# Moving four of sixteen outer products of an RWKV scan from VectorE to GpSimd, and reordering TensorE around them

## The chip, the cores and the metric

The kernel runs on all 8 NeuronCores of one Trainium2 chip. Each core computes one of 8 batch rows by itself; the cores exchange nothing. The metric is device time in microseconds of the slowest core. Of three runs of the kernel before, the median is 170.51 us (170.34 to 170.86).

## The reference

Two blocks run one after the other on a sequence of 100 tokens with 512 channels. The first is a cross attention with an MLP (its state sequence is the context). The second is an RWKV block with 32 heads of 16 channels, whose time mixing is a recurrence over the tokens:

```python
def step(s, inp):
    k_l, v_l, w_l, r_l = inp
    a = k_l[..., :, None] * v_l[..., None, :]
    out = jnp.einsum('bhs,bhst->bht', r_l, faaaa * a + s)
    s_new = a + w_l[..., None] * s
    return (s_new, out)
...
y = ((y - gm) * jax.lax.rsqrt(gv + EPS)).reshape(B, L, C) * gn_w + gn_b
x = x + y * g @ Wo.T
```

Here `r`, `k`, `v` are projections (Wr, Wk, Wv) of a token mixed with its predecessor, `g` is the SiLU of the same with Wg, `w` a decay. A feed-forward part with sigmoid and squared ReLU ends the block. Everything is fp32.

## The kernel before

Every engine has a program of its own, written out by hand in order; semaphores tie them together. Each engine runs its list strictly in that order, so a wait holds all that stands behind it. The attention, the MLP, the layer norm and the mixing take the first 111 us and are not touched. The stage of the change is the scan, from about 111 to 140 us, and what follows (group norm, Wo, the feed-forward part) runs to 168.5 us.

Channels lie on 128 partitions in KT = 4 column groups, tokens along the free dimension, so a tile of all 512 channels by 100 tokens has 128x400 elements. The state of each head has 16 columns, one for each value channel t (RS = 16). For each column t the kernel does this:

- **spread(t)** (TensorE, L635, L648): two matmuls with the selection matrix `pick` copy value channel t of each head to the partitions of its keys, into one of three PSUM banks `VB_BANKS` in turn (5, 6, 2). A bank is free again when the outer product that read it is done (L646).
- **outer(t)** (VectorE, L1161): that tile times `k32`, written to `Z[:, t]`, one token later.
- **scan(t)** (VectorE, L1166): `tensor_tensor_scan` over `Z[:, t]` with the decay in PSUM bank 7.
- **product(t)** (GpSimd, L1284 to L1288, for t below 15; VectorE, L1189, for t = 15): `Z[:, t]` times `r32`, the receptance.
- **collect(t)** (TensorE, L652, L662): a matmul with 32 output partitions that sums over the keys into the `Y_BANK`.

On VectorE the order is outer(t + 1), scan(t), with `interpolate(GATE)` behind scan(4), the product `rk` behind scan(8) and the bonus behind scan(13). On GpSimd the products follow each other; ahead of product 5 it makes the gate's mixed input, `mix(GATE)` (L1273 to L1275), which waits for `interpolate(GATE)`. GpSimd's products wait for `r32`, ScalarE's copy of the finished Wr projection (L935). GpSimd does not read PSUM here; VectorE and ScalarE do.

TensorE fills the time between spreads with other work that is due: the Wr projection (4 tiles of 8 recorded matmuls, L611), `mix_product(GATE)` (L594), which feeds `interpolate(GATE)`, and the Wg projection, whose first tile waits for `mix(GATE)` (`xf_pool`, L603). Its order is written out from L675 to L711. ScalarE's list in this stage is: copy `k32` (L930), four copies scaled by the bonus (`ku_done`, L932), copy `r32` (L935), and the gate's Silu when Wg is complete (L938). `project_gate_bias` (L665) starts the Wo product with the gate's part.

Of the kernel before, what the change touches and what calls it, by code (L numbers as in the profile page):

```python
# [6 lines left out]
B, T, C = 8, 100, 512  # L7
# [3 lines left out]
KT = C // P  # L11
# [75 lines left out]
def xattn_rwkv_kernel(nc, d, out):  # L87
    from contextlib import ExitStack

    with ExitStack() as ctx:  # L90
# [128 lines left out]
        v2 = pair("v_values", KT, T)  # L219
        pick = rounded("pick", RS, P)  # L220
# [47 lines left out]
        VB_BANKS = [5, 6, 2]  # L268
        W_BANK = 7
        Y_BANK, RK_BANK, CENTER_BANKS, GNVAR_BANK, GNSTD_BANKS = 3, 1, (2, 6), 7, (5, 1)  # L270
# [4 lines left out]
        BY_POOL = [t for t in range(RS) if t not in BY_VECTOR]  # L275

# [3 lines left out]
        def sems(*names):  # L280
# [38 lines left out]
            "v_kept", "v_rounded", "v_rest", "k_kept", "r_kept", "pick_ready")  # L319
        vb_full, a_done, scan_done, p_pool, p_dve, y_full, ku_done, rk_done, rk_full, bonus_done = sems(  # L320
# [44 lines left out]
        def _(pe):  # L365
# [269 lines left out]
            def spread(t):  # L635
# [6 lines left out]
                if t == 2:  # L642

                    pe.wait_ge(ku_done, KT)
                if t >= len(VB_BANKS):
                    pe.wait_ge(a_done, t - len(VB_BANKS) + 1)  # L646
# [5 lines left out]
            def collect(t):  # L652

                if t == 0:

                    pe.wait_ge(lerp_done, LERP_ORDER.index(KEY) + 1)
# [20 lines left out]
            project(REC, "Wr", (0, 1))  # L677
            spread(2)
            project(REC, "Wr", (2,))
            spread(3)  # L680
            project(REC, "Wr", (3,))
            spread(4)
            mix_product(GATE)
            spread(5)
            spread(6)
            spread(7)
            spread(8)
            collect(0)
            spread(9)
            collect(1)  # L690
            spread(10)
            for m in range(KT):
                project(GATE, "Wg", (m,))
                spread(11 + m)
# [23 lines left out]
            keep_warm(2, 3, ident)  # L718
# [5 lines left out]
            keep_warm(2, 3, ident)  # L724
# [7 lines left out]
            keep_warm(1, 3, ident)  # L732
# [40 lines left out]
        def _(act):  # L773
# [154 lines left out]
            act.activation(bank(W_BANK)[:, :, 1:T], w_exp[:, :, 0:T - 1], ACT.Exp, scale=-1.0).then_inc(w_done, 1)  # L928
            act.wait_ge(proj_full, 2 * KT)
            act.copy(k32, bank(PROJ_BANK[KEY])).then_inc(k_kept, 1)  # L930
            for m in range(KT):
                act.activation(rk[:, m, :], PS[:, PROJ_BANK[KEY], m * T:(m + 1) * T], ACT.Copy,  # L932
                               scale=col("bonus", m)).then_inc(ku_done, 1)
            act.wait_ge(proj_full, 3 * KT)
            act.copy(r32, bank(PROJ_BANK[REC])).then_inc(r_kept, 1)  # L935

# [449 lines left out]
```

## Time and profile before

| | before |
|---|---|
| median of 3 runs | 170.51 us |
| the profiled execution, its own time | 170.68 us |
| its span, first to last instruction, slowest core (5) | 168.5 us |
| spans of the 8 cores | 167.2 to 168.5 us |
| mean granted TensorE clock of the cores | 0.825 to 0.828 |
| busy: TensorE, weight loads, VectorE, ScalarE, GpSimd | 162.5, 135.5, 99.6, 77.0, 31.4 us |

The profile is of one execution, on the slowest core. Busy time is the sum of recorded instructions; for TensorE the ends of matmuls are modelled, so that 96% busy means that it seldom waits, not that it works at its peak. One fp32 matmul shows as two records, one of the rounded type fp32r as one. The chain of waits follows the work that ended last back through whatever released each step; its lengths are the distances from start to start and so are better prices for a packed engine than the durations of single records, which overlap.

### The profile page before, as it was taken

How to read it: one execution, taken by the hardware profiler on the slowest of the kernel's cores; microseconds unless marked ns; L12 is line 12 of the kernel's file. 1: busy time of each engine (PE TensorE's matmuls, PEld its weight loads, DVE VectorE, ACT ScalarE, POOL GpSimd, SP SyncE). 2: the span in 40 equal slices, each digit the busy share in tenths (PEclk: the TensorE clock that was granted, in tenths of full speed). 3: DMA queues.
4: the chain of work that ended last, by engine and by line, in shares of the span. 5: the costliest groups of instructions: out<-in, count | busy, mean ns of one | idle time of the engine just before them, and what ended most of it. 6: DMA issues, size and time to landing. Idle time of an engine off the chain costs nothing.

```text
span 168.5 us, 2785 instructions; the slowest of 8 cores (167.2 to 168.5 us)
## 1 busy us (share of the span) xinstructions
PE 162.5 (96%) x1059; PEld 135.5 (80%) x1059; DVE 99.6 (59%) x247; ACT 77.0 (46%) x194; POOL 31.4 (19%) x53
## 2 busy tenths in 40 slices
PE   7799999999999999999999999999999999999992
PEld 7499897777787798899878899999577446889981
DVE  2395746765963367654655580347999953347703
ACT  3244514645674479666675780252202912009410
POOL 1000000001900000000001009400997782000000
PEclk9998888888888888888888888888888888888888
DMA  4999999999960199999993000000000000000001
GB/s 128 236 319 300 337 342 333 333 280 323 325 243 25 42 335 305 307 309 323 338 373 148 0 2 4 0 2 0 0 4 0 0 0 0 4 0 0 0 0 49
DMA packets 4886, 25.57 MB, mean 152 GB/s; under 512 B 660, under 2 KB 989, under 8 KB 2442
## 3 DMA queue, kind: packets, MB, share of 16 engines
q1 hardware_dynamic: 4870, 25.40, 46.8%
q8 instruction: 8, 0.13, 0.3%
q14 instruction: 4, 0.03, 0.1%
q10 hardware_dynamic: 4, 0.00, 0.0%
HBM read 25.20 MB, written 0.20 MB: 151 GB/s over the span
## 4 chain that ended last, share of the span: by engine, by line
PE 87%; DVE 7%; DMA 3%; ACT 1%; issue 1%; DVEq 0%; ACTq 0%
PE PS L554 10%; PE PS L611 9%; PE PS L388 6%; PE PS L368 6%; PE PS L369 6%; PE PS L370 6%; PE PS L375 4%; PE PS L459 4%; PE PS L662 4%; PE PS L648 3%; PE PS L671 3%; DMA arena<-in_v_b 3%; PE PS L751 3%; PE PS L594 3%; PE PS L496 3%; PE PS L426 3%
## 5 line engine op out<-in xcount | busy, mean ns | idle before, releaser
L554 PEld LDWEIGHTS PS<-arena 128*128 128x128 f32 x128 | 19.3, 222 | 1.7 <-issue 0.4
L554 PE MATMUL PS<-arena 128*128 128x100 f32 x128 | 19.1, 305 | 0.2 <-DVE arena L1074 0.2
L611 PE MATMUL PS<-arena 128*128 128x100 f32 x128 | 18.8, 307 | 0.0
L611 PEld LDWEIGHTS PS<-arena 128*128 128x128 f32 x128 | 18.3, 222 | 0.5 <-issue 0.3
L1288 POOL TENSOR_TENSOR arena<-arena 128x400 f32<-128x400 f32 x15 | 15.3, 1043 | 13.4 <-ACT arena L935 10.6
L375 PEld LDWEIGHTS PS<-arena 128*128 128x128 f32 x96 | 15.4, 241 | 2.2 <-POOL arena L1240 1.0
L375 PE MATMUL PS<-arena 128*128 128x128 f32 x96 | 16.1, 329 | 1.0 <-POOL arena L1240 1.0
L1169 DVE TENSOR_TENSOR_SCAN arena<-PS,arena 128x400 f32<-128x400 f32 x16 | 15.5, 976 | 0.0
L805 ACT ACTIVATE arena<-arena 100x461 f32<-100x461 f32 x16 | 10.7, 673 | 4.7 <-DVE arena L1019 4.7
L1163 DVE TENSOR_TENSOR arena<-PS,arena 128x396 f32<-128x396 f32 x16 | 8.8, 555 | 4.7 <-ACT arena L930 3.8
L1087 DVE TENSOR_TENSOR down_w_lo<-arena,down_w_hi 128x512 fp32r<-128x512 f32 x16 | 11.0, 685 | 0.5 <-ACT down_w_hi L860 0.5
L1248 POOL TENSOR_TENSOR arena<-arena 100x512 f32<-100x512 f32 x2 | 2.5, 1275 | 40.4 <-DMA arena<-in_mlp_b 40.4
L1019 DVE CUSTOM_DVE_ANT_0 arena<-PS,arena 100x461 f32<-100x461 f32 x16 | 9.2, 633 | 1.1 <-PE PS L441 1.1
L860 ACT CAST down_w_hi<-arena 128x512 fp32r<-128x512 f32 x15 | 9.2, 615 | 1.2 <-PE PS L370 1.2
L459 PEld LDWEIGHTS PS<-arena 100*115 100x115 f32 (+1 forms) x64 | 8.4, 194 | 1.4 <-ACT arena L811 0.6
L1098 DVE TENSOR_TENSOR arena<-PS,arena 128x100 f32<-128x100 f32 x16 | 4.1, 260 | 9.2 <-PE PS L554 8.3
L459 PE MATMUL PS<-arena 100*115 100x100 f32 (+1 forms) x64 | 9.2, 296 | 0.2
L869 ACT ACTIVATE arena<-arena 128x100 f32<-128x100 f32 x16 | 6.0, 377 | 6.2 <-DVE arena L1098 6.2
L1268 POOL COPY arena<-arena 128x4 f32<-128x4 f32 x1 | 0.2, 192 | 42.9 <-PE PS L370 42.9
L368 PE MATMUL PS<-down_w_hi,hidden_lo 128*100 128x512 f32 x16 | 7.9, 496 | 0.1
L648 PE MATMUL PS<-v_values_lo,pick 128*128 128x400 f32 x16 | 7.6, 477 | 0.2 <-DVE arena L1163 0.2
L779 ACT ACT_TABLE_LOAD x6 | 7.7, 1283 | 0.1
(191 smaller groups left out, 332.1 us busy)
## 6 DMA issues: line engine op xcount, KB each, us to landing
arena<-in_up_w SPq DMA_DIRECT2D x4, 1024.0 KB, 20.7
arena<-in_down_w SPq DMA_DIRECT2D x4, 1024.0 KB, 18.7
arena<-in_hk SPq DMA_DIRECT2D x4, 488.0 KB, 7.8
arena<-in_mix_w SPq DMA_DIRECT2D x1, 1280.0 KB, 8.5
arena<-in_v_w SPq DMA_DIRECT2D x1, 1024.0 KB, 11.7
arena<-in_q_w SPq DMA_DIRECT2D x2, 512.0 KB, 13.2
arena<-in_out_w SPq DMA_DIRECT2D x1, 1024.0 KB, 9.9
arena<-in_Wv SPq DMA_DIRECT2D x1, 1024.0 KB, 11.5
```

Of the source, the lines that this page charges most:

```text
L368: pe.matmul(out, left[1], right[0], start=start, stop=False)
L369: pe.matmul(out, left[0], right[1], start=False, stop=False)
L370: return pe.matmul(out, left[0], right[0], start=False, stop=stop)
L375: pe.matmul(PS[:, b, 0:P], w, w, start=True, stop=True)
L459: mm = pe.transpose(PS[0:KSZ[kt], KT_BANKS[kt], j * T:(j + 1) * T], probs[g][0:T, j, KOFF[kt]:KOFF[kt] + KSZ[kt]], ident[0:T, 0:T])
L554: mm = pe.matmul(PS[:, UP_BANKS + j % 4, 0:T], up_w[:, j // UP_TILES, k, (j % UP_TILES) * P:(j % UP_TILES + 1) * P], normed[:, k, :], star ...
L611: mm = pe.matmul(PS[:, PROJ_BANK[f], m * T:(m + 1) * T], l1_w[name][:, k, m * P:(m + 1) * P], xf[f][:, k, :], start=(k == 0), stop=(k == K ...
L648: mm = pe.matmul(PS[:, VB_BANKS[t % len(VB_BANKS)], 0:N], pick[:, t, :], flat(v2[part]), start=(part == 1), stop=(part == 0))
L805: act.activation(probs[g][0:T, j, :], S[0:T, hd % 4, :], ACT.Exp, scale=-1.0, bias=neg_max[0:T, hd:hd + 1], accum_out=row_sum[0:T, hd:hd + ...
L1087: dve.tensor_tensor(lo, down_w[:, k, :], hi.bitcast(F32), ALU.subtract).then_inc(down_lo, 1)
L1169: dve.tensor_tensor_scan(z, PS[:, W_BANK, 0:N], z, 0.0, ALU.mult, ALU.add).then_inc(scan_done, 1)
L1288: pool.tensor_tensor(Z[:, t, :, :], Z[:, t, :, :], r32, ALU.mult).then_inc(p_pool, 1)
```

## The change

Four of the outer products, those of state columns 2, 4, 6 and 8 (`OUTER_BY_POOL`), are made by GpSimd. ScalarE copies the spread tile of each from PSUM into one of two SBUF buffers `v_spread` (`keep_spread`), GpSimd multiplies that with `k32` into `Z`. The bank of such a spread is free when ScalarE's copy is done (`vb_kept`), and VectorE's scan of such a column waits for `a_pool`. The four outer products stand on GpSimd ahead of all products with `r32`; `mix(GATE)` stands ahead of product 4 and no longer of product 5. On ScalarE the copies stand behind `k32` (spread 2), behind the bonus copies (4 and 6) and behind `r32` (8). TensorE's order is new: the tiles of Wr, the mixing product and the tiles of Wg alternate with spreads, and `collect(0)` and `collect(1)` move from ahead of the first Wg tile to behind its second and third. PSUM banks 2 and 3 change roles between the spreads and Y, with the waits that go with them.

```diff
@@ -217,6 +217,7 @@
         z_at = -(-top[0] // 8) * 8
         Z = place(RS, KT, T)
         v2 = pair("v_values", KT, T)
+        v_spread = [place(KT, T) for _ in range(2)]
         pick = rounded("pick", RS, P)
         fv_w = [rounded("fWv_hi", KT, SPLIT), rounded("fWv_lo", KT, C, at=l1_w_at["fWv"])]
 
@@ -265,14 +266,17 @@
 
         LERP_ORDER, XF_ORDER = (VAL, W, KEY, REC, GATE), (VAL, W, KEY)
         PROJ_BANK = {VAL: 1, KEY: 2, REC: 0, GATE: 4}
-        VB_BANKS = [5, 6, 2]
+        VB_BANKS = [5, 6, 3]
         W_BANK = 7
-        Y_BANK, RK_BANK, CENTER_BANKS, GNVAR_BANK, GNSTD_BANKS = 3, 1, (2, 6), 7, (5, 1)
+        Y_BANK, RK_BANK, CENTER_BANKS, GNVAR_BANK, GNSTD_BANKS = 2, 1, (3, 6), 7, (5, 1)
         WO_BANKS, FK_BANKS, FR_BANK, FV_BANKS = (4, 0), (0, 1, 3, 4), 2, 5
 
 
         BY_VECTOR = [RS - 1]
         BY_POOL = [t for t in range(RS) if t not in BY_VECTOR]
+
+        OUTER_BY_POOL = [2, 4, 6, 8]
+        OUTER_BY_VECTOR = [t for t in range(RS) if t not in OUTER_BY_POOL]
 
         def sem(name):
             return ctx.enter_context(nc.semaphore(name))
@@ -317,6 +321,7 @@
+        a_pool, vb_kept = sems("kv_by_pool", "v_spread_kept")
@@ -639,11 +644,12 @@
                     pe.wait_ge(v_lo, 1)
 
                     pe.wait_ge(lerp_done, 4)
-                if t == 2:
-
-                    pe.wait_ge(ku_done, KT)
                 if t >= len(VB_BANKS):
-                    pe.wait_ge(a_done, t - len(VB_BANKS) + 1)
+                    before = t - len(VB_BANKS)
+                    if before in OUTER_BY_POOL:
+                        pe.wait_ge(vb_kept, OUTER_BY_POOL.index(before) + 1)
+                    else:
+                        pe.wait_ge(a_done, OUTER_BY_VECTOR.index(before) + 1)
                 for part in (1, 0):
                     mm = pe.matmul(PS[:, VB_BANKS[t % len(VB_BANKS)], 0:N], pick[:, t, :], flat(v2[part]), start=(part == 1),
                                    stop=(part == 0))
@@ -653,7 +659,7 @@
 
                 if t == 0:
 
-                    pe.wait_ge(lerp_done, LERP_ORDER.index(KEY) + 1)
+                    pe.wait_ge(ku_done, KT)
                 if t in BY_VECTOR:
                     pe.wait_ge(p_dve, BY_VECTOR.index(t) + 1)
                 else:
@@ -674,24 +680,30 @@
 
             spread(0)
             spread(1)
-            project(REC, "Wr", (0, 1))
             spread(2)
+            project(REC, "Wr", (0,))
+            spread(3)
+            project(REC, "Wr", (1,))
+            spread(4)
+            spread(5)
             project(REC, "Wr", (2,))
-            spread(3)
+            spread(6)
             project(REC, "Wr", (3,))
-            spread(4)
+            spread(7)
             mix_product(GATE)
-            spread(5)
-            spread(6)
-            spread(7)
             spread(8)
+            spread(9)
+            spread(10)
+            project(GATE, "Wg", (0,))
+            spread(11)
+            project(GATE, "Wg", (1,))
+            spread(12)
             collect(0)
-            spread(9)
+            project(GATE, "Wg", (2,))
+            spread(13)
             collect(1)
-            spread(10)
-            for m in range(KT):
-                project(GATE, "Wg", (m,))
-                spread(11 + m)
+            project(GATE, "Wg", (3,))
+            spread(14)
             collect(2)
             collect(3)
             pe.wait_ge(rk_done, 1)
@@ -715,13 +727,13 @@
-            keep_warm(2, 3, ident)
+            keep_warm(2, 2, ident)
...
-            keep_warm(2, 3, ident)
+            keep_warm(2, 2, ident)
...
-            keep_warm(1, 3, ident)
+            keep_warm(1, 2, ident)
@@ -926,13 +938,24 @@
                      act_spare[:, 0:1].rearrange("p (a b) -> p a b", b=1).to_broadcast([P, KT, 1])).then_inc(w_done, 1)
             act.wait_ge(dec_exp, KT)
             act.activation(bank(W_BANK)[:, :, 1:T], w_exp[:, :, 0:T - 1], ACT.Exp, scale=-1.0).then_inc(w_done, 1)
+            def keep_spread(n):
+
+                act.wait_ge(vb_full, OUTER_BY_POOL[n] + 1)
+                if n >= 2:
+                    act.wait_ge(a_pool, n - 1)
+                act.copy(v_spread[n % 2], bank(VB_BANKS[OUTER_BY_POOL[n] % len(VB_BANKS)])).then_inc(vb_kept, 1)
+
             act.wait_ge(proj_full, 2 * KT)
             act.copy(k32, bank(PROJ_BANK[KEY])).then_inc(k_kept, 1)
+            keep_spread(0)
             for m in range(KT):
                 act.activation(rk[:, m, :], PS[:, PROJ_BANK[KEY], m * T:(m + 1) * T], ACT.Copy,
                                scale=col("bonus", m)).then_inc(ku_done, 1)
+            keep_spread(1)
+            keep_spread(2)
             act.wait_ge(proj_full, 3 * KT)
             act.copy(r32, bank(PROJ_BANK[REC])).then_inc(r_kept, 1)
+            keep_spread(3)
 
             act.wait_ge(proj_full, 4 * KT)
             act.activation(gate, bank(PROJ_BANK[GATE]), ACT.Silu).then_inc(g_done, 1)
@@ -1164,13 +1187,16 @@
                                   ALU.mult).then_inc(a_done, 1)
 
             def scan(t):
-                dve.wait_ge(a_done, t + 1)
+                if t in OUTER_BY_POOL:
+                    dve.wait_ge(a_pool, OUTER_BY_POOL.index(t) + 1)
+                else:
+                    dve.wait_ge(a_done, OUTER_BY_VECTOR.index(t) + 1)
                 z = flat(Z[:, t, :, :])
                 dve.tensor_tensor_scan(z, PS[:, W_BANK, 0:N], z, 0.0, ALU.mult, ALU.add).then_inc(scan_done, 1)
 
             outer(0)
             for t in range(RS):
-                if t + 1 < RS:
+                if t + 1 in OUTER_BY_VECTOR:
                     outer(t + 1)
                 scan(t)
                 if t == 4:
@@ -1280,9 +1306,13 @@
                 pool.tensor_tensor(fr_w[1][:, k, :], l1_w["fWr"][:, k, :], fr_w[0][:, k, :].bitcast(F32),
                                    ALU.subtract).then_inc(fw_lo, 1)
 
+            pool.wait_ge(k_kept, 1)
+            for n, t in enumerate(OUTER_BY_POOL):
+                pool.wait_ge(vb_kept, n + 1)
+                pool.tensor_tensor(Z[:, t, :, 1:T], v_spread[n % 2][:, :, 0:T - 1], k32[:, :, 0:T - 1], ALU.mult).then_inc(a_pool, 1)
             pool.wait_ge(r_kept, 1)
             for t in BY_POOL:
-                if t == 5:
+                if t == 4:
                     mix(GATE)
                 pool.wait_ge(scan_done, t + 1)
                 pool.tensor_tensor(Z[:, t, :, :], Z[:, t, :, :], r32, ALU.mult).then_inc(p_pool, 1)
```

## Rows read from the trace of the kernel before

**Rows 1.** The page: the span, and the share of TensorE.

```profile
span 168.5 us, 2785 instructions; the slowest of 8 cores (167.2 to 168.5 us)
...
PE 162.5 (96%) x1059; PEld 135.5 (80%) x1059; DVE 99.6 (59%) x247; ACT 77.0 (46%) x194; POOL 31.4 (19%) x53
```

**Rows 2.** Four stretches: us, busy (instructions) by engine, granted clock, DMA share, GB/s.

```profile
8.00:10.00 2.00, 2.00 (x11) 1.81 (x10) 2.00 (x5) 0.73 (x2) 0.00 (x0) 1.00 1.05 299
12.00:16.00 4.00, 4.00 (x19) 3.68 (x18) 1.93 (x5) 1.08 (x3) 0.00 (x0) 0.81 0.94 289
111.00:123.00 12.00, 11.80 (x65) 9.36 (x64) 10.37 (x16) 3.22 (x7) 5.38 (x6) 0.81 0.00 1
123.00:141.00 18.00, 18.00 (x92) 11.00 (x92) 14.61 (x23) 5.68 (x15) 14.36 (x15) 0.81 0.00 1
```

**Rows 3.** Waits of TensorE: us in total, times, longest us.

```profile
PE PS L648 <- DVE arena L1163: 0.2, 1, 0.2
```

**Rows 4.** Chain of waits, core 5: start us, us, engine and line.

```profile
111.94 2.11 PE PS L611 x16
...
121.43 0.70 PE PS L648 x2
122.13 0.94 PE PS L662 x2
123.08 0.63 PE PS L648 x2
123.71 1.29 PE PS L611 x8
125.00 0.44 PE PS L648 x2
...
129.88 0.95 PE PS L662 x4
...
138.52 1.76 PE PS L662 x10
...
150.04 2.93 PE PS L375 x22
```

**Rows 5.** Timeline of GpSimd: start us, us, line, operation, [idle before, releaser].

```profile
117.62 5.02 POOL L1288 TENSOR_TENSOR arena<-arena 128x400 f32<-128x400 f32 x5 [10.57 <-ACT arena L935]
122.58 0.98 POOL L1275 TENSOR_TENSOR arena<-arena 128x400 f32<-128x400 f32 x1
...
135.54 1.03 POOL L1288 TENSOR_TENSOR arena<-arena 128x400 f32<-128x400 f32 x1 [0.80 <-DVE arena L1169]
```

**Rows 6.** Timeline of ScalarE, the copy r32.

```profile
117.05 0.49 ACT L935 COPY arena<-PS 128x400 f32<-128x400 f32 x1 [4.48 <-PE PS L611]
```

**Rows 7.** Timeline of VectorE, scan stage.

```profile
114.53 0.57 DVE L1163 TENSOR_TENSOR arena<-PS,arena 128x396 f32<-128x396 f32 x1 [0.92 <-PE PS L648]
...
120.36 0.55 DVE L1143 TENSOR_TENSOR arena<-PS,arena 128x400 f32<-128x400 f32 x1
120.82 0.56 DVE L1163 TENSOR_TENSOR arena<-PS,arena 128x396 f32<-128x396 f32 x1
121.30 0.98 DVE L1169 TENSOR_TENSOR_SCAN arena<-PS,arena 128x400 f32<-128x400 f32 x1
...
136.38 0.63 DVE L1189 TENSOR_TENSOR arena<-arena 128x400 f32<-128x400 f32 x1
```

**Rows 8.** Timeline of TensorE, its start and the scan stage.

```profile
0.99 4.20 PE L375 MATMUL PS<-arena 128*128 128x128 f32 x20 [0.99 <-POOL arena L1240]
6.25 1.10 PE L381 MATMUL PS<-arena 128*128 128x512 f32 x2 [1.06 <-DMA arena<-in_v_b]
...
114.12 0.38 PE L648 MATMUL PS<-v_values_hi,pick 128*128 128x400 f32 x1
...
117.28 1.21 PE L594 MATMUL PS<-arena 128*128 128x100 f32 x8
...
119.92 0.38 PE L648 MATMUL PS<-v_values_hi,pick 128*128 128x400 f32 x1
```

## The prediction

> **What bounds the kernel now.** I read the engine shares of the page first: TensorE is busy for 96% of the 168.5 us span [rows 1]. The two stretches of the scan stage, 111 to 123 us and 123 to 141 us, say the same of this stage: TensorE 11.80 of 12.00 us and 18.00 of 18.00 us, at a granted clock of 0.81 of its 2.4 GHz level [rows 2]. The waits of TensorE name only one in the stage, 0.2 us of a spread for a VectorE outer product [rows 3]. The chain of waits then gives prices and two soft places: a spread that stands alone between projections takes 0.44 us, one after waiting takes 0.70 us, the one ahead of the first gate tile takes 0.63 us, and from 123.71 us the chain runs on TensorE to the last `collect` at 138.52 + 1.76 = 140.28 us [rows 4]. So VectorE, which the change relieves, holds up perhaps 0.5 us in all: 0.70 and 0.63 against 0.44 each [rows 4]. The reader should next see what starts at 123.71 us: the first Wg tile, which needs GpSimd's gate mix. That mix ran from 122.58 us for 0.98 us and so ended at 123.56 us [rows 5]. It stood behind five products, which began at 117.62 us [rows 5], as soon as ScalarE's copy `r32` (117.05 + 0.49 us) was there [rows 6]. GpSimd looks free (10.6 us idle ahead of that) but its order is fixed, and this mix is already what TensorE reaches last.
>
> **The change, part by part.**
>
> (a) VectorE loses four outer products. One takes 0.48 us from its start to that of the scan behind it (120.82 to 121.30 us) and a scan takes 0.98 us [rows 7]: 4 x 0.48 = 1.9 us off VectorE. TensorE is the bound, so at most the 0.5 us above comes back. It is worth that only if nothing else is late at the first Wg tile; something is, so I take 0.
>
> (b) ScalarE gains four copies of 0.49 us (the price of the equal copy `r32`, [rows 6]), 2.0 us on an engine that is idle for most of the stage. Three are taken behind spreads 2, 4 and 6 and only release spreads 5, 7 and 9. The fourth stands behind `r32` and waits for spread 8. Queued behind it is only the gate's Silu, which comes much later.
>
> (c) GpSimd gains four outer products. Its like is the product of 128x400, 5.02 us for five, so about 1.0 us each [rows 5]. Bounds: 0.98 us (the mix, [rows 5]) and 1.12 us, twice VectorE's 0.56 us for the same tile [rows 7]. I take 1.0, by its like; the upper end would add 0.1 us to the path. The first three lie in GpSimd's idle time. The fourth does not: it waits for spread 8 and stands ahead of all products with `r32` and of the gate's mix.
>
> (d) When is spread 8 ready? Ahead of its end TensorE has the same work in both kernels: nine spreads, four Wr tiles, the gate's mixing product. Before, the end of its last matmul is 119.92 + 0.38 = 120.30 us [rows 8]. The new order has one changeover more between kinds of matmul and one wait less, under 0.1 us each way. The waits inside it are met: spread 5 needs the copy of spread 2, which is there by some 113.1 us, and 7 that of 4, by some 116.2 us, both over 2 us ahead. So 120.30 + 0.03 us (spread 2 ended at 114.12 + 0.38 = 114.50 us [rows 8], its reader began at 114.53 us [rows 7]) + 0.49 us copy + 0.08 us (`r32` 117.54 us to GpSimd 117.62 us, [rows 5, 6]) puts the fourth outer product at 120.90 us.
>
> (e) The gate's mix is moved from ahead of product 5 to ahead of product 4. So five GpSimd instructions stand ahead of it from the late start on (one outer product, four products), as five did before from 117.62 us. It moves by the whole difference, 120.90 - 117.62 = 3.28 us, and ends at 126.84 us. What fed it before is no longer late: the mixing product, which ended at 117.28 + 1.21 = 118.49 us [rows 8] and has spreads 5, 6 and 7 ahead of it now, ends near 119.9 us, and VectorE, which now idles for it some 1.5 us, has interpolated by 120.5 us (0.55 us, [rows 7]).
>
> (f) TensorE's order. After spread 8 it has only spreads 9 and 10 ahead of the first Wg tile. Spread 9 ends near 120.7 us, spread 10 waits for outer product 7 (interpolate 120.4, scan 5 to 121.3, outer 7 to 121.8 us) and ends at 122.3 us. Then it waits for the mix: 123.71 + 3.28 = 126.99 us. That is a stall of 4.7 us, and spreads 11 to 15 and all collects queue behind it. `collect(0)` and `collect(1)`, which filled this place, now come after it. One alone takes 0.94 us, as much as two side by side at 0.95 us [rows 4], so spreading them out saves nothing: 2 x 0.94 = 1.88 us are added behind the stall (bounds: 1.62 us by the odd one in the run of five, 1.76 less 0.95 us for a pair, and 2.0 us).
>
> (g) The rest, from the first Wg tile to the last collect, is 140.28 - 123.71 = 16.57 us of packed TensorE work and stays. VectorE and GpSimd have room in it: VectorE's last product ended at 136.38 + 0.63 = 137.01 us [rows 7] and GpSimd's last at 136.57 us [rows 5]. Now both follow spread 15 (about 5.2 us later) less the spare outer products, some 140.5 us, and collects 14 and 15 want them only at about 145 us. The gate bias is fed by Silu after Wg tile 3, with the same work between as before. Banks 2 and 3 change roles: the wait for `ku_done` moves from spread 2 to `collect(0)`, where it was met 10 us earlier; the warming matmuls keep their number. Each of these at 0. After 140.28 us nothing is changed.
>
> (h) The clock. No stall of this length is in the trace. From below: a wait of 1.06 us ahead of the bias row (6.25 us) [rows 8] is followed by stretches at a granted 1.00 and then 0.81 [rows 2], so cost 0. From above: the first matmuls, ahead of which the engine had done nothing, took 4.20 us for 20 records of 128 columns, 0.21 us each [rows 8], against 2.93 us for 22, 0.133 us each, later [rows 4]. The ratio 1.58 is about that of the 1.2 GHz level to 0.81 of 2.4 GHz. At 0.21 us per 128 columns a Wg tile (8 records of 100 columns) takes 1.31 instead of 1.05 us (2.11 us for two, [rows 4]) and a spread (two of 400 columns, half as many passes) 0.66 instead of 0.44 us; 4.2 us of it, two tiles and two spreads and a little, lose 1.05 us. I take that, since 4.7 us empty, with 1.2 us of waiting just ahead of it, is nearer to a start from nothing than to a gap of 1 us, and since the time is that of the slowest of eight cores. It may be two such stretches long: 2.1 us.
>
> Sum: 3.28 + 1.88 + 1.05 = 6.2 us on the profiled execution's 170.68 us (span 168.5 us, 2.2 us around it), 176.9 us. The median of before is 0.17 us below that execution, so **176.7 us**. Range 175.0 to 178.3 us.
>
> The Trainium skill (TensorE: Matmul & The Clock Gate, Part 1) says that the array is gated to 1.2 GHz when idle and rises under sustained work. It supports the 1.05 us; without it the sum would be 175.7 us.
>
> **Rivals.**
> 1. The stall is there but the clock level holds: 3.28 + 1.88 = 5.16 us, 175.7 us. For it: the spread's wait of 0.2 us [rows 3] and the gap of 1.06 us [rows 8] were followed by no slower matmuls. Against it: both are far shorter than 4.7 us.
> 2. The stall makes the granted clock rise. In the first stretches it was 1.00 before it fell to 0.81 by 12 us [rows 2]; dense work from 7.35 us (6.25 + 1.10 us, [rows 8]) had 1.00 for about 5 us. 5 us at 1.00 save at most 0.19 x 5 = 0.95 us: 174.7 us. The same page says that a limiter takes a die to 13/16 of the clock when three of its cores run dense matmuls and holds it while the load lasts; an empty 4.7 us on all cores could release it. The trace's 0.81 agrees with the level; nothing in it shows a release.
> 3. The other side: GpSimd's mix is there when TensorE reaches the first Wg tile. Then the relief of VectorE is all that is left: no stall, the 0.5 us comes back, 170.0 us. It decides where the mix ends by about 122.3 us, that is where the five instructions ahead take 0.1 us instead of 5.0 us, or where the fourth outer product starts by 116.4 us. Spread 8 cannot be there before 120 us. It would need me to have misread the order of GpSimd's queue.
> 4. Worse: the slow level lasts through the rest of the stage: 16.6 + 1.9 us at 1.31 to 1.05 us are 4.5 us instead of 1.05 us: up to 180.2 us; half of it gives 178.5 us.
>
> **How the numbers follow.** Forecast (stall and one slow stretch) 0.50; rival 1 0.27; rival 2 0.07; rival 3 0.03; rival 4 0.13. The range leaves out rivals 2 in part, 3 and 4 in part. A difference of 0.3% (0.5 us) is about what can be told from none; faster 0.02, same 0.02, slower 0.96.
>
> **What would show it.** In the changed profile: the longest wait of TensorE is that of the first Wg tile for GpSimd's gate mix, 4 to 5 us; GpSimd's fourth outer product starts near 120.9 us and its mix ends near 126.8 us; the last collect ends near 145.4 us or, with the slow stretch, 146.5 us; the tiles behind the stall are slower than 1.05 us if the clock fell; VectorE's time falls by 1.9 us without effect. It is wrong if TensorE has no wait over 2 us between 120 and 130 us, or if the work behind 140.28 us becomes longer.

## The result, and the profile after

The changed kernel takes 177.37 us (median of 10 runs, 176.41 to 177.73) against 170.68 us for the kernel before (10 runs, 170.34 to 170.99). The ratio is 1.0391, with a 95% interval of 1.0373 to 1.0409: slower by 6.7 us. The forecast was 176.7 us in a range of 175.0 to 178.3 us. The profiled execution took 177.18 us. In some executions, here and in the experiments, pairs of cores or all of them had a granted clock near 1.00 and ended 15 us or more sooner; the slowest core, which sets the time and is read below, had 0.81.

The page of the slowest core: the span, the busy shares, and the granted clock in 40 slices. These answer to [rows 1].

```profile
span 175.4 us, 2792 instructions; the slowest of 8 cores (155.7 to 175.4 us)
...
PE 165.2 (94%) x1059; PEld 137.5 (78%) x1059; DVE 97.3 (55%) x243; ACT 78.9 (45%) x198; POOL 34.8 (20%) x57
...
PEclk9998888888888888888888888888657888888888
```

TensorE's share fell from 96% to 94%, and in one place its clock reads 6, 5 and 7 tenths, a dip that the kernel before does not have. The stretches of that place (us, busy of TensorE, weight loads, VectorE, ScalarE, GpSimd, granted clock) answer to [rows 2]:

```profile
110.00:122.00 12.00, 10.67 (x66) 9.95 (x65) 9.26 (x14) 5.19 (x11) 4.48 (x6) 0.81 0.00 1
122.00:127.00 5.00, 0.94 (x4) 0.97 (x5) 4.06 (x6) 0.00 (x0) 5.00 (x7) 0.71 0.00 0
127.00:129.00 2.00, 2.00 (x10) 1.99 (x10) 0.19 (x1) 0.00 (x0) 2.00 (x3) 0.50 0.03 8
129.00:131.00 2.00, 2.00 (x9) 1.61 (x8) 1.28 (x2) 0.00 (x0) 2.00 (x3) 0.50 0.00 0
131.00:133.00 2.00, 2.00 (x7) 0.78 (x7) 1.47 (x2) 0.00 (x0) 2.00 (x3) 0.64 0.00 0
133.00:147.00 14.00, 14.00 (x64) 6.38 (x63) 6.40 (x9) 5.69 (x15) 7.58 (x8) 0.81 0.00 0
```

From 122 to 127 us TensorE worked 0.94 of 5.00 us while GpSimd worked all of them. Then the granted clock was 0.50, which is the 1.2 GHz level, to some 132 us. TensorE's waits answer to [rows 3], where the longest of the stage was 0.2 us:

```profile
PE PS L616 <- POOL arena L1301: 4.2, 1, 4.2
PE PS L654 <- DVE arena L1186: 1.2, 1, 1.2
```

GpSimd's timeline (start us, us, line) answers to [rows 5]. L1312 is an outer product, L1318 the products with `r32`, L1301 the gate's mix:

```profile
120.17 0.88 POOL L1312 TENSOR_TENSOR arena<-arena 128x396 f32<-128x396 f32 x1 [2.08 <-ACT arena L946]
121.00 4.00 POOL L1318 TENSOR_TENSOR arena<-arena 128x400 f32<-128x400 f32 x4
124.97 0.95 POOL L1301 TENSOR_TENSOR arena<-arena 128x400 f32<-128x400 f32 x1
```

The fourth outer product stands at 120.17 us behind spread 8; four products and the mix follow without a gap, to 125.92 us. The chain of waits (start us, us, engine, line, records) answers to [rows 4], with spreads on L654, projections on L616, collects on L668:

```profile
126.06 2.00 PE PS L616 x8
128.06 0.71 PE PS L654 x2
128.78 1.66 PE PS L616 x8
130.44 0.71 PE PS L654 x2
131.15 1.32 PE PS L668 x2
132.47 1.25 PE PS L616 x8
...
134.17 0.94 PE PS L668 x2
135.11 1.26 PE PS L616 x8
...
145.44 1.76 PE PS L668 x10
```

Ahead of these lines the chain runs on GpSimd, through the four instructions above. It reaches the first Wg tile at 126.06 us and stays on TensorE, as before. The first two tiles take 2.00 and 1.66 us and the spreads 0.71 us, against 1.29, 1.04 and 0.44 us in [rows 4]. The last collect ends at 145.44 + 1.76 = 147.20 us. Spread 0 started at 110.24 us here and at 110.86 us before. From there to the end of the last collect the stage takes 36.96 us, against 29.42 us: 7.5 us more, of which the earlier start hides 0.6 us. Behind it nothing changed: 28.2 us to the end in both.

### The profile page after: what moved, and what is told of

It is laid out like the page before. It is cut to its first block, busy times and chain, and to the rows that moved or that the text cites. A ratio compares the mean times of both kernels' runs of the same rounds, so it can differ in the third digit from the quotient of the medians.

```text
span 175.4 us, 2792 instructions; the slowest of 8 cores (155.7 to 175.4 us)
## 1 busy us (share of the span) xinstructions
PE 165.2 (94%) x1059; PEld 137.5 (78%) x1059; DVE 97.3 (55%) x243; ACT 78.9 (45%) x198; POOL 34.8 (20%) x57
## 4 chain that ended last, share of the span: by engine, by line
PE 89%; POOL 4%; DVE 2%; issue 2%; ACT 1%; DVEq 0%; POOLq 0%; ACTq 0%
PE PS L616 10%; PE PS L559 10%; PE PS L380 7%; PE PS L393 6%; PE PS L373 6%; PE PS L374 5%; PE PS L375 5%; PE PS L668 4%; PE PS L464 4%; PE PS L654 3%; PE PS L677 3%; PE PS L763 3%; PE PS L599 3%; PE PS L501 3%; PE PS L431 2%; PE PS L747 2%
## 5 line engine op out<-in xcount | busy, mean ns | idle before, releaser
L616 PEld LDWEIGHTS PS<-arena 128*128 128x128 f32 x128 | 19.7, 236 | 6.6 <-issue 6.5
L616 PE MATMUL PS<-arena 128*128 128x100 f32 x128 | 20.5, 323 | 4.2 <-POOL arena L1301 4.2
L559 PEld LDWEIGHTS PS<-arena 128*128 128x128 f32 x128 | 19.3, 222 | 1.7 <-issue 0.4
L559 PE MATMUL PS<-arena 128*128 128x100 f32 x128 | 19.1, 305 | 0.2 <-DVE arena L1097 0.2
L380 PEld LDWEIGHTS PS<-arena 128*128 128x128 f32 x96 | 15.7, 245 | 2.2 <-POOL arena L1266 1.0
L1318 POOL TENSOR_TENSOR arena<-arena 128x400 f32<-128x400 f32 x15 | 15.1, 1033 | 4.9 <-DVE arena L1195 4.9
L1186 DVE TENSOR_TENSOR arena<-PS,arena 128x396 f32<-128x396 f32 x12 | 6.6, 558 | 10.2 <-PE PS L654 6.4
L654 PE MATMUL PS<-v_values_lo,pick 128*128 128x400 f32 x16 | 7.9, 494 | 1.2 <-DVE arena L1186 1.2
L668 PE MATMUL PS<-arena 128*32 128x400 f32 x32 | 8.1, 604 | 0.0
## 6 DMA issues: line engine op xcount, KB each, us to landing
arena<-in_v_w SPq DMA_DIRECT2D x1, 1024.0 KB, 11.4
```

What stands on the lines that cost most here:

```text
L380: pe.matmul(PS[:, b, 0:P], w, w, start=True, stop=True)
L559: mm = pe.matmul(PS[:, UP_BANKS + j % 4, 0:T], up_w[:, j // UP_TILES, k, (j % UP_TILES) * P:(j % UP_TILES + 1) * P], normed[:, k, :], star ...
L616: mm = pe.matmul(PS[:, PROJ_BANK[f], m * T:(m + 1) * T], l1_w[name][:, k, m * P:(m + 1) * P], xf[f][:, k, :], start=(k == 0), stop=(k == K ...
L654: mm = pe.matmul(PS[:, VB_BANKS[t % len(VB_BANKS)], 0:N], pick[:, t, :], flat(v2[part]), start=(part == 1), stop=(part == 0))
L668: pe.matmul(PS[j * DH:(j + 1) * DH, Y_BANK, 0:N], gather[:, i, :], flat(Z[:, t, :, :]), start=(i == 0), stop=(i == RS // VQ - 1)).then_inc ...
L1318: pool.tensor_tensor(Z[:, t, :, :], Z[:, t, :, :], r32, ALU.mult).then_inc(p_pool, 1)
```

## The experiments

Three groups of four kernels ran, each on one chip. The first group (mix early, fill, collects back, mix later) had a granted clock near 1.00, with 155.05 us for the kernel before (7 runs, 153.26 to 157.04), so it is read by its traces. The second (the changed kernel again, three outer products, mix early and a pause, groups of four) had 0.81 and 170.62 us. The third (fill and collects again, the grouping on the kernel before, the product from PSUM) had both clocks and no ratio is given; its times are those of executions whose slowest core had 0.81 to 0.83, with 170.2 to 170.7 us for the kernel before. Places in the stage are counted from the start of spread 0, which compares cores and chips as long as they have the same clock.

**The gate's mix ahead of the fourth outer product.**

```diff
             for n, t in enumerate(OUTER_BY_POOL):
+                if n == 3:
+                    mix(GATE)
                 pool.wait_ge(vb_kept, n + 1)
...
-                if t == 4:
-                    mix(GATE)
```

> The changed kernel with one move on GpSimd: the gate's mix stands ahead of the fourth outer product (column 8) and not ahead of product 4. Theory A (GpSimd's order makes the stall): the mix starts when VectorE has interpolated, near 119.75 us on the changed kernel's own clock, and ends near 120.7 us. The first Wg tile then waits only for spread 10, near 121.6 us and not 126.06 us. The 4.2 us wait goes, no matmul runs at the lower level, and the last collect ends near 142.7 us in place of 147.1 us or earlier: 170.5 to 171.5 us. Rival B (the new order of TensorE and the copies cost the time, the wait only covers it): 174 us or more, with another wait in its place.

Measured: 158.29 us, ratio 1.0255 (1.016 to 1.035). No run of the changed kernel stands beside it, and no time at 0.81, which theory A named. But cores 0, 1, 6 and 7 of the changed kernel's own profile had a clock near 1.00: there the first Wg tile starts 14.5 us behind spread 0, here 10.1 us. The wait for the mix is gone, and in that place the granted clock stays at 1.00, as theory A said. On five of eight cores another wait stands at the end of the stage. TensorE's waits, and the timelines of VectorE and GpSimd, on the slowest core:

```profile
PE PS L668 <- DVE arena L1215: 2.8, 1, 2.8
```

```profile
121.73 5.99 DVE L1215 TENSOR_TENSOR arena<-arena 128x400 f32<-128x400 f32 x1
```

```profile
109.05 14.98 POOL L1318 TENSOR_TENSOR arena<-arena 128x400 f32<-128x400 f32 x15
123.96 3.33 POOL L1321 TENSOR_TENSOR fWv_lo<-arena,fWv_hi 128x320 fp32r<-128x320 f32 x4
```

VectorE's product of column 15 (L1215) took 5.99 us for work that takes 0.63 us in [rows 7]. It ended 0.4 us after GpSimd's row of nineteen instructions, which had no gap from 109.05 to 127.29 us. Behind this wait the clock fell after all on the slowest core:

```profile
128.00:130.00 2.00, 2.00 (x5) 0.76 (x4) 0.64 (x2) 0.00 (x0) 0.00 (x0) 0.50 0.00 0
```

It fell on core 2 too; on cores 0, 4 and 7, with the same wait of 2.8 us, it stayed at 1.00. On the other three cores VectorE's product took 0.74 us. GpSimd had no pause there either (the expectation of the run with the pause, below, says that it had one): the product of its row that started 0.25 us behind VectorE's took 1.38 us and not 1.05 us. Core 3:

```profile
121.47 0.74 DVE L1215 TENSOR_TENSOR arena<-arena 128x400 f32<-128x400 f32 x1
121.72 1.38 POOL L1318 TENSOR_TENSOR arena<-arena 128x400 f32<-128x400 f32 x1
```

The last collect ended 26.3 us behind spread 0 on these three, and 29.6 to 30.3 us behind it on the five. So the stall was cured and a second mechanism came out that the change as it stands does not reach. It had to be taken away to judge the first.

**Fill for the stall.** The same edit ran twice.

```diff
             spread(10)
+            keep_warm(15, 4, ident)
             project(GATE, "Wg", (0,))
```

> The changed kernel with 15 warming matmuls of 128 columns (0.267 us each, 4.0 us) put ahead of the first Wg tile, so that TensorE works through the stall on nothing. Nothing else moves, the mix ends at the same time. Theory A (an empty TensorE falls to the lower level and pays 2.6 us behind the stall): the granted clock stays at 0.81 through 126 to 132 us, the first Wg tile takes 1.05 us and not 1.7 us, and the time is 174.5 to 175.2 us. Rival B (the tiles behind the stall are slow because GpSimd and VectorE read the same memory beside them): unchanged, 177.4 us.

> The same kernel as the run with 15 warming matmuls in the stall, which met a granted clock of 1.00 and had no run of the changed kernel beside it. Here compared with 177.4 to 177.7 us for the changed kernel at 0.81. Theory A (2.6 us of the loss are the lower clock behind the stall): 174.8 to 175.3 us, no stretch at 0.50, first Wg tile 1.2 us or less. Rival B (the tiles are slow for another reason): 177.5 us.

Measured: 158.28 us at a clock of 1.00 (ratio 1.0245), and in the last group 175.33 us (9 runs, 175.08 to 176.39), 2.0 to 2.3 us under the changed kernel's 177.4 and 177.7 us on other chips. A stretch of the second, core 0, then its timeline of TensorE:

```profile
128.00:130.00 2.00, 2.00 (x13) 1.34 (x11) 1.87 (x3) 0.00 (x0) 2.00 (x3) 0.81 0.00 0
```

```profile
126.34 1.30 PE L616 MATMUL PS<-arena 128*128 128x100 f32 x8 [0.24 <-POOL arena L1302]
...
127.91 1.21 PE L616 MATMUL PS<-arena 128*128 128x100 f32 x8
...
143.41 1.83 PE L668 MATMUL PS<-arena 128*32 128x400 f32 x10
```

The mix comes as late as before (first Wg tile 15.8 us behind spread 0, as in the changed kernel), but the clock stays at 0.81 and the second tile takes 1.21 us as a record, not 1.86 us. GpSimd and VectorE do the same beside it, so rival B falls. The last collect ends 34.74 us behind spread 0 (110.50 to 145.24 us), against 36.96 us on the slowest core of the changed kernel: there the lower clock costs 2.2 us. On the other cores of the changed kernel at 0.81 it ends at 36.0 to 36.8 us, so the same waits cost 1.3 us at the least.

**The two collects back in the stall.** Also run twice.

```diff
             spread(10)
+            collect(0)
+            collect(1)
             project(GATE, "Wg", (0,))
...
-            collect(0)
             project(GATE, "Wg", (2,))
             spread(13)
-            collect(1)
```

> The changed kernel with the collects of columns 0 and 1 put back ahead of the first Wg tile, into the stall. Theory A: they cost nothing there (products 0 and 1 are done at 122.0 and 123.0 us), so 1.88 us go: 175.5 us if the clock still falls, 172.9 us if two short pieces of work in the stall keep the level. Rival B (the collects were hidden behind other work where they stood): 177.4 us.

> The same kernel as the run with the collects of columns 0 and 1 in the stall, at 0.81 if granted so. The clock fell there although the two collects split the stall, so now theory A expects only the 1.88 us of the two collects: 175.5 to 175.9 us, a stretch at 0.50 still behind. Rival B (they were hidden where they stood): 177.5 us.

Measured: 157.41 us (ratio 1.0128, interval 1.000 to 1.0257), and 174.26 us (6 runs, 173.52 to 175.48) in the last group, some 3.3 us under the changed kernel where 1.9 us was expected. On core 2 of its profiled execution the clock fell all the same, with 1.91 us of collects inside the stall and a wait of 2.0 us behind them, but later: the first tile was still fast. Timeline of TensorE on it:

```profile
121.90 1.91 PE L668 MATMUL PS<-arena 128*32 128x400 f32 x4 [0.35 <-POOL arena L1318]
125.79 1.30 PE L616 MATMUL PS<-arena 128*128 128x100 f32 x8 [1.98 <-POOL arena L1301]
...
127.36 1.86 PE L616 MATMUL PS<-arena 128*128 128x100 f32 x8
```

On core 3 of the same execution, with the same waits, the clock stayed at 0.81. Its stretch behind the stall, and its last collects:

```profile
127.00:130.00 3.00, 3.00 (x23) 3.00 (x22) 1.97 (x4) 0.00 (x0) 3.00 (x4) 0.81 0.03 5
```

```profile
140.98 1.83 PE L668 MATMUL PS<-arena 128*32 128x400 f32 x10
```

That tells the two parts apart. Without a slow stretch the last collect ends 32.41 us behind spread 0 on core 3 (110.40 to 142.81 us) and 34.74 us in the fill run, which differs in the place of the two collects: they are worth 2.3 us. On core 2 it ends at 33.69 us, so its slow stretch cost 1.3 us. The gain is the collects and a part of the clock's price, of another size from core to core.

**The mix one product later.**

```diff
-                if t == 4:
+                if t == 5:
                     mix(GATE)
```

> The changed kernel with the gate's mix ahead of product 5, as in the kernel before, and not of product 4. Theory A (every GpSimd instruction ahead of the mix is on the path): 1.0 us more, 178.3 us, the wait of the first Wg tile 5.2 us. Rival B (the mix is fed by something else): no change, 177.4 us.

Measured: 161.47 us (ratio 1.0443, interval 1.0315 to 1.0572). TensorE's wait for the mix:

```profile
PE PS L616 <- POOL arena L1301: 5.2, 1, 5.2
```

The wait is 5.2 us. The fill run of the same group has the mix where the changed kernel has it: there it ended 5.78 us behind the start of the fourth outer product (109.69 to 115.47 us), here 6.75 us (109.66 to 116.41 us). That is one product more, and theory A holds: the first Wg tile starts 15.5 us behind spread 0, against 14.5 us on the changed kernel's cores near 1.00. With no run of the changed kernel in this group the 1.0 us on the whole time was not measured.

**The changed kernel again.** No edit.

> The changed kernel as it is, for comparison on the same chip as the other runs of this group. In the earlier group the granted clock was near 1.00 and the kernel before took 155.05 us. If it is so here: first Wg tile 4.2 us late behind the gate's mix, an 0.50 granted clock behind it, 160.0 us against 155.1 us. At 0.81: 177.4 us against 170.7 us.

Measured: 177.68 us, ratio 1.0407 (1.0363 to 1.0452), with the same 4.2 us wait. It is the mark for the next three.

**Three outer products on GpSimd.**

```diff
-        OUTER_BY_POOL = [2, 4, 6, 8]
+        OUTER_BY_POOL = [2, 4, 6]
...
-            keep_spread(3)
```

> The changed kernel with GpSimd making columns 2, 4 and 6 only; column 8 goes back to VectorE and its copy goes. Theory A (the fourth outer product alone makes the products and so the mix late, as it needs spread 8): the products start with r32 about 2.9 us earlier, the mix ends about 2.9 us earlier (at 0.81), TensorE's wait falls from 4.2 to about 1.3 us, no matmul runs at 0.50, and the time falls by 5 to 5.5 us at 0.81 (172 us) and by 3 to 4 us at 1.00. Rival B (the three early ones delay just as much): less than 1.5 us gained.

Measured: 174.89 us, ratio 1.0240 (1.0199 to 1.0282), a gain of 2.8 us and not of 5 to 5.5. Waits, and the stretch behind them with the granted clock:

```profile
PE PS L616 <- POOL arena L1300: 1.5, 1, 1.5
PE PS L654 <- DVE arena L1185: 1.2, 1, 1.2
```

```profile
124.00:126.00 2.00, 2.00 (x10) 1.99 (x10) 2.00 (x4) 0.00 (x0) 2.00 (x3) 0.50 0.03 8
```

The first Wg tile starts at 123.44 us, 13.1 us behind spread 0 and so 2.7 us sooner than in the run beside it (15.8 us): the fourth outer product made 2.7 of the 4.2 us, as theory A said. The part that missed is the clock. Behind a wait of 1.5 us, with one of 1.2 us shortly ahead of it, it fell to 0.50 on all eight cores.

**Mix early, and a pause for VectorE.** To the first experiment is added:

```diff
+            pool.wait_ge(p_dve, 1)
             for k in range(KT):
                 pool.wait_ge(fw_hi, KT + k + 1)
```

> The run with the gate's mix ahead of the fourth outer product, and in it GpSimd waits for VectorE's product of column 15 before its last four instructions (rest of fWv). In the run without this wait, VectorE's product took 5.99 us on five cores, up to the end of GpSimd's unbroken row, and 0.74 us on the three cores where GpSimd paused once. Theory C (VectorE's instruction with two SBUF inputs gets in only where GpSimd pauses): 0.6 to 2.9 us (from its start to GpSimd's last product at the latest, and 0.6 us), TensorE's wait for it falls from 2.8 to under 1 us on all cores, all cores are alike, and the time is 2.5 to 3.5 us under that of the run without the wait at a clock of 1.00; faster than the kernel before there. Rival D (the 5.99 us have another cause, such as the data or the semaphore): still about 6 us from its start, no gain.

Measured: 170.99 us (11 runs), ratio 1.0015 (0.999 to 1.004): of the 7.1 us that the change loses in this group, the early mix and the pause together give back 6.7 us, with a few lines on GpSimd. TensorE's waits and the two timelines:

```profile
PE PS L654 <- DVE arena L1186: 1.2, 1, 1.2
```

```profile
135.19 2.00 DVE L1215 TENSOR_TENSOR arena<-arena 128x400 f32<-128x400 f32 x1
```

```profile
121.80 14.96 POOL L1318 TENSOR_TENSOR arena<-arena 128x400 f32<-128x400 f32 x15
137.27 3.32 POOL L1322 TENSOR_TENSOR fWv_lo<-arena,fWv_hi 128x320 fp32r<-128x320 f32 x4 [0.51 <-DVE arena L1215]
```

VectorE's product started at 135.19 us and took 2.00 us: it ended 0.4 us after GpSimd's row did (136.76 us), and TensorE did not need it before. How much of the 6.7 us is the pause was not measured at this clock. On the two cores at 1.00 the last collect ended 26.4 us behind spread 0, where it ended 29.6 to 30.3 us behind it on the five held cores of the first experiment. The clock stayed at 0.81, so a wait of 1.2 us alone is harmless here. The first Wg tile starts 11.4 us behind spread 0, against 12.8 us in the kernel before. That is not VectorE's relief alone: two collects no longer stand ahead of it, and TensorE waits 1.2 us for outer product 7 instead. The two collects behind it take that back, and the stage ends 30.2 us behind spread 0, against 29.4 us.

**Collects in groups of four.** To that is added:

```diff
-            collect(0)
...
-            collect(1)
...
-            collect(2)
-            collect(3)
+            for t in range(4):
+                collect(t)
...
-            collect(4)
-            for t in range(5, 9):
+            for t in range(4, 8):
                 collect(t)
             project_gate_bias(0)
             project_gate_bias(1)
-            for t in range(9, RS):
+            for t in range(8, RS):
                 collect(t)
-                if t == 10:
+                if t == 11:
                     project_gate_bias(2)
```

> The same with the collects in groups of four that write to four different groups of 32 PSUM partitions: 0 to 3, 4 to 7, 8 to 11, 12 to 15, in place of 1, 1, 2, 5, 2, 5. In the trace a group of one takes 0.94 us, of two 0.95 us, of five 1.76 us (at 0.81), so four groups of four take 3.8 us and not 7.3 us. Theory E (they overlap in TensorE): TensorE's busy time in the stage falls by 3.5 us; the end gains that as far as GpSimd and VectorE allow, that is 2 to 3 us at 0.81 and about 0.5 us at 1.00, where product 14 and 15 then end last. Rival F (four side by side cost as one after the other): no gain.

Measured: 168.59 us (5 runs, 168.51 to 168.98), ratio 0.9885 (0.982 to 0.9949): 2.4 us under the run before it, and 1.2% under the kernel before. Its chain of waits, and VectorE's product of column 15:

```profile
128.43 0.96 PE PS L668 x8
...
134.09 1.23 PE PS L668 x8
...
136.56 2.16 PE PS L668 x8
```

```profile
134.92 2.74 DVE L1212 TENSOR_TENSOR arena<-arena 128x400 f32<-128x400 f32 x1
```

Four collects take 0.96 us, as two did; theory E holds. The last two groups take 1.23 and 2.16 us, as they wait for products. The last one waits for VectorE's, done at 137.66 us, 0.4 us behind GpSimd's product 14. On core 3 that instruction took 0.74 us, without a pause of GpSimd.

**The grouping on the kernel before.** The same edit of the collects, nothing of the change.

> The kernel before, with nothing of the change, but with the collects in four groups of four as in the run that took 168.6 us. It asks whether that gain needs the moved outer products. Theory G (the grouping alone gains): behind the first Wg tile four groups of 0.96 us take the place of 5.4 us of collects, 1.6 us less; spreads 9 and 10 wait for VectorE instead: 169.0 us. Rival H (VectorE, unrelieved, then ends last): 170 to 170.6 us.

Measured: 170.52 to 171.76 us in four executions, against 170.2 to 170.7 us: no gain. The profiled execution was the fifth, at a clock of 1.00; its waits and a stretch behind them:

```profile
PE PS L648 <- DVE arena L1160: 2.2, 3, 1.2
```

```profile
114.00:116.00 2.00, 2.00 (x11) 2.00 (x10) 2.00 (x4) 0.00 (x0) 1.88 (x2) 0.50 0.00 0
```

Without collects between spreads 8, 9 and 10 TensorE waits for VectorE three times, 2.2 us in all, and then runs at 0.50, on six of the eight cores. That is a price which neither theory had. The first Wg tile starts 12.0 us behind spread 0 here, and 10.1 us behind it where VectorE is relieved (mix early, the same clock): with the collects out of the way, the relief and the new orders of TensorE and GpSimd are worth 1.9 us at this place. With VectorE relieved this place holds one wait of 1.2 us. So the grouping pays with the moved outer products and not without them; that the clock is the reason at 0.81 too was not profiled.

**VectorE's last product from PSUM.** To the grouped kernel, without the pause:

```diff
-        GNSTD_BANKS = (5, 1)
-        WO_BANKS = (4, 0)
+        GNSTD_BANKS = (5, 0)
+        WO_BANKS = (4, 1)
...
+                    pe.wait_ge(bonus_done, 1)
...
-                if t == 4:
+                if t == 6:
                     interpolate(GATE)
...
-                    dve.tensor_tensor(Z[:, t, :, :], Z[:, t, :, :], r32, ALU.mult).then_inc(p_dve, 1)
+                    dve.tensor_tensor(Z[:, t, :, :], Z[:, t, :, :], bank(PROJ_BANK[REC]), ALU.mult).then_inc(p_dve, 1)
```

> The grouped kernel with three changes: GpSimd's row is unbroken again (no wait for column 15), VectorE's product of column 15 reads the receptance from its PSUM bank and so has one SBUF input, and VectorE interpolates the gate behind scan 6 and not behind scan 4. Theory C (two SBUF inputs on VectorE wait for GpSimd to pause): this product takes 0.55 to 0.65 us on all cores although GpSimd never pauses, against 5.99 us, 2.00 us and 2.74 us in three runs before it. TensorE's 1.2 us wait for outer product 7 goes, the last collects end with GpSimd's product 14: 167.5 to 168.2 us. Rival D (another cause): the product takes over 2 us again and the time is 168.6 us or more.

Measured: 168.3 to 168.5 us in three executions at 0.82. VectorE's product, now with one input in PSUM, and GpSimd's row:

```profile
133.49 0.57 DVE L1213 TENSOR_TENSOR arena<-arena,PS 128x400 f32<-128x400 f32 x1
```

```profile
122.40 14.96 POOL L1316 TENSOR_TENSOR arena<-arena 128x400 f32<-128x400 f32 x15
137.33 3.31 POOL L1319 TENSOR_TENSOR fWv_lo<-arena,fWv_hi 128x320 fp32r<-128x320 f32 x4
```

It stood in the middle of a row that GpSimd ran without a gap from 122.40 to 140.64 us, and took 0.57 us on all eight cores. So with one input in PSUM it is not held, and D falls. The time is not told from 168.59 us. The last collects wait for GpSimd's product 14 now, and no longer for VectorE. What that saved, the later interpolation took: the mix and GpSimd's row behind it came 0.46 us later, and product 14 ended 26.7 us behind spread 0, just where VectorE's product had ended in the run before.

## Why the prediction was right, and where its terms were off

**The mechanism held.** Steps (d) to (f): spread 8, copy, fourth outer product, four products, mix, first Wg tile. Counted from spread 0, the outer product was put at 10.04 us and started at 9.93 us; the mix was put at 15.98 us and ended at 15.68 us; the first tile moved by 2.98 us where 3.28 us was forecast. The excess of 0.30 us is the start, 0.11 us, and step (c): the outer product took 0.83 us to the start of the product behind it (0.88 us as a record), under the lower bound of 0.98 us. The runs with the mix early, one product later, and without the fourth outer product moved the first tile by 4.4, 1.0 and 2.7 us, so this is shown and not only argued. Rival 3 falls: the mix came 4.2 us after TensorE was ready.

**The collects, step (f), were mis-sized.** One takes 0.94 us, as forecast, but the projection tile behind it takes 1.26 us and not 1.04 us: 2 x (0.94 + 0.22) = 2.3 us where the term was 1.88 us. The run with the two collects back in the stall gives 2.3 us as well (34.74 less 32.41 us). In the kernel before the collects stood beside spreads, which took 0.70 and 0.63 us [rows 4], and all above 0.44 us was put down to waiting.

**The clock, step (h), was mis-sized by half.** That it would fall was right, so rivals 1 and 2 fall; behind the slow stretch it is 0.81 again and not 1.00. Rival 4 falls in its mechanism, as the slow stretch does not last to the end of the stage. The term was 1.05 us. The chain gives 0.71 + 0.27 + 0.62 + 0.27 + 0.38 = 2.25 us for two tiles, two spreads and a collect against their times at 0.81, and the fill gives 2.2 us. That is near the 2.1 us which step (h) named for two stretches and did not take, and half of rival 4's 4.5 us. Two sizes were wrong. The work done at 0.50 lasted 6 us and not the 4.2 us of the start of the trace. And a Wg tile took 1.56 to 1.70 us in it (128.57 to 130.13 us, 126.06 to 127.76 us), not 1.31 us: its 8 records of 100 columns cost more than 100/128 of 8 records of 128 columns. Why was not tested. The size is also a matter of the core: with the same waits the stage took 36.0 to 37.0 us on the four cores at 0.81.

**Sum.** 2.98 + 2.3 + 2.25 = 7.5 us in the stage, the 36.96 less 29.42 us measured; forecast 3.28 + 1.88 + 1.05 = 6.2 us. The whole kernel lost 6.7 us by the medians and 6.9 us by the two spans, because the profiled core entered the stage 0.6 us sooner. That is a difference between cores and not the change: in the kernel before spread 0 started at 109.8 to 110.9 us, latest on the slowest core, and in the changed kernel at 110.0 to 110.8 us on the cores at 0.81. So the forecast came within 0.7 us in part by luck, with two terms too small, one too large, and that offset in its favour.

**Step (a) at 0** was right for the change as it stands. But its reading that VectorE holds up 0.5 us in all is too simple. The chain of the kernel before, in the part that rows 4 leave out, runs on VectorE for 6.9 us, from the outer product behind spread 2 to the one that frees the bank for spread 9 (121.39 us):

```profile
114.53 0.57 DVE arena L1163
...
120.90 0.49 DVE arena L1163
```

TensorE had other work beside it, and two collects between spreads 8, 9 and 10, so that all but 0.2 us did not show as a wait. Where these collects are moved away, VectorE's pace comes out: 2.2 us of waits in the kernel before (the grouping, at a clock of 1.00), one of 1.2 us with VectorE relieved. The rest of the 0.5 us, the slow spread ahead of the first Wg tile, has a collect ahead of it and no wait, as the projection tiles above.

**Step (g)** held: VectorE's last product and GpSimd's product 14 were done at 142.3 and 141.9 us, 1.4 to 1.8 us later than the 140.5 us forecast, but over 3 us ahead of the last group of collects.

## What to carry to other kernels

Before work goes to an engine that looks idle, write down its queue around the moved instruction: what it must wait for, what stands behind it, and who waits for the last of that. Here one 0.9 us multiplication that needed a late input held back a mix that TensorE needed. Setting the mix ahead of it, and ending GpSimd's row with a pause for VectorE, took back 6.7 of 7.1 us. And a wait of TensorE costs more than its length where the clock falls behind it: the matmuls at 0.50 are added, 1.3 to 2.2 us in the changed kernel.

## What the runs showed of the hardware that was not expected

**A row of GpSimd without a gap can hold VectorE to its end where both of VectorE's inputs lie in SBUF.** The product of 128x400 took 5.99 us (mix early, five cores), 4.7 us (the runs with the collects in the stall, three cores at a clock of 1.00), 2.00 us (with a pause, at 0.81) and 2.74 us (groups of four), each time up to 0.4 us behind the end of GpSimd's row. With one input in PSUM it took 0.57 us inside such a row. The Trainium skill (Advanced Engine Details and Errata, GPSIMD Details) says that GpSimd shares a read and a write interface with VectorE and conflicts with VectorE instructions that have two SBUF inputs. The runs agree, and show that the conflict can be one-sided for 6 us.

It is not so that VectorE gets in only where GpSimd pauses. On four cores (three of mix early, one of groups of four) it got in inside a row without a gap and took 0.74 us. In the kernel before and in the changed kernel its product, 0.63 us, ran while GpSimd went from product 14 to its last four instructions without a gap. GpSimd paid: the instruction that it started 0.15 us behind VectorE's took 1.19 us, and the next 0.85 us. GpSimd's own wait ahead of product 14, 0.80 us in [rows 5], was over 0.84 us before VectorE's product began. Kernel before:

```profile
136.53 1.19 POOL L1291 TENSOR_TENSOR fWv_lo<-arena,fWv_hi 128x320 fp32r<-128x320 f32 x1
```

What decides which engine gets in stays open. Two cores of the first experiment had VectorE's start at the same distance from GpSimd's next instruction (0.25 us); one took 5.99 us and the other 0.74 us.

**The clock can fall after short waits that lie close together, and the same waits do not always bring it down.** It went to 0.50 on all eight cores behind a wait of 1.2 us followed by one of 1.5 us (three outer products), on six of eight behind waits of 2.2 us in all (the grouping on the kernel before), on one of two cores at 0.81 behind 1.2, 0.35 and 2.0 us with 1.91 us of collects between, and on two of five behind one of 2.8 us (mix early). It stayed on every core behind a wait of 1.2 us alone (mix early, with a pause), and at 0.81 behind one of 1.0 us (the product from PSUM). Nor did the level of 0.81 go by whole dies, as rival 2 has it: in the changed kernel's profile cores 0 and 1 had 0.98 and cores 2 and 3, of the same die, 0.81.
